# Negated means in GpSimd's normalisation, 64-token tiles in the attention weighting, keys ahead of the feed-forward output

## What was changed

GpSimd negates all means of a strip in one small operation of its own and then normalises with (add, multiply) where it had (subtract, multiply). The weighting `weigh` works on two tiles of 64 tokens where it had four of 32. In step 0 of a strip TensorE makes two thirds of the next strip's keys ahead of the feed-forward output, and ScalarE stores the first third ahead of it.

```diff
 # TensorE, weigh(n, p)
-                for part in range(4):
-                    tok_ = slice(32 * part, 32 * part + 32)
+                for half in range(2):
+                    tok_ = slice(64 * half, 64 * half + 64)
                     mm(pv[tok_, at:at + NH * VC], probs[0:C, p % 2, NH, tok_],
-                       vrest[:, 2 * p + part // 2, :, :].rearrange("p i d -> p (i d)"),
-                       start=True, stop=False, skip_group_check=True, tile_position=(0, 32 * part))
+                       vrest[:, 2 * p + half, :, :].rearrange("p i d -> p (i d)"),
+                       start=True, stop=False, skip_group_check=True, tile_position=(0, 64 * half))
                 for i in range(NH):
-                    for part in range(4):
-                        tok_ = slice(32 * part, 32 * part + 32)
+                    for half in range(2):
+                        tok_ = slice(64 * half, 64 * half + 64)
                         last = mm(pv[tok_, at + i * VC:at + (i + 1) * VC],
-                                  probs[:, p % 2, i, tok_], vmain[:, 2 * p + part // 2, i, :],
+                                  probs[:, p % 2, i, tok_], vmain[:, 2 * p + half, i, :],
                                   start=False, stop=True, skip_group_check=True,
-                                  tile_position=(0, 32 * part))
+                                  tile_position=(0, 64 * half))
 # TensorE, strip(n, par, on)
                     if p == 0:
+                        if ahead:
+                            make_keys(n + 1, 0)
+                            make_keys(n + 1, 1)
                         if b2:
                             pe.wait_ge(exp_ready.sem, exp_ready.at(n, 2))
                             output(n - 2, 0)
                             output(n - 2, 1)
-                        if ahead:
-                            make_keys(n + 1, 0)
-                            make_keys(n + 1, 1)
 # ScalarE, strip(n, on, par)
                     if p == 0:
+                        if ahead:
+                            store_keys(n + 1, 0)
                         if b2:
                             output(n - 2, 0)
                             output(n - 2, 1)
                         if ahead:
-                            store_keys(n + 1, 0)
                             store_keys(n + 1, 1)
 # GpSimd
+            def negate_means(step, at):
+                pool.wait_ge(root.sem, root.at(at, 1))
+                pool.sem_inc(gate, 1)
+                P.tensor_scalar(neg_mean[:, :], mv_xs[:, :, 0], -1.0, 0.0, ALU.mult, ALU.add
+                                ).then_inc(mean_ready.sem, 1)
+                pool.wait_ge(mean_ready.sem, mean_ready.at(step, 1))
+                pool.sem_inc(gate, 1)
             def normalise_x(n):
-                pool.wait_ge(root.sem, root.at(n - 2, 1))
-                pool.sem_inc(gate, 1)
                 for t in range(XT):
-                    last = P.tensor_scalar(x_new[:, t, 0:C], x_new[:, t, 0:C], mv_xs[0:XP, t, 0:1],
-                                           rs_y[0:XP, AT_X + t:AT_X + t + 1], ALU.subtract, ALU.mult)
+                    last = P.tensor_scalar(x_new[:, t, 0:C], x_new[:, t, 0:C], neg_mean[0:XP, t:t + 1],
+                                           rs_y[0:XP, AT_X + t:AT_X + t + 1], ALU.add, ALU.mult)
                 last.then_inc(x_normed.sem, 1)
             def normalise_stream(n):
-                pool.wait_ge(root.sem, root.at(n + 2 + (n == N - 2), 1))
-                pool.sem_inc(gate, 1)
...
                 for t in range(TILES):
-                    last = P.tensor_scalar(xn2[:, t, 0:C], x2[:, t, :], mv_xs[:, XT + t, 0:1],
-                                           rs_y[:, AT_S + t:AT_S + t + 1], ALU.subtract, ALU.mult)
+                    last = P.tensor_scalar(xn2[:, t, 0:C], x2[:, t, :], neg_mean[:, XT + t:XT + t + 1],
+                                           rs_y[:, AT_S + t:AT_S + t + 1], ALU.add, ALU.mult)
             def strip(n, on):
...
+                negate_means(n, n)
+                if on.x2:
                     normalise_x(n + 2)
                 if on.b2:
                     normalise_stream(n - 2)
```

More of the change, by code:

```diff
@@ L226, in build @@
         power = sb("power", [128, TILES])
+        neg_mean = sb("neg_mean", [128, XT + TILES])
         h16c = sb("h16c", [128, 4, 512], F16)
@@ L349, in build @@
         root = signal("root", 1)
+        mean_ready = signal("mean_ready", 1)
         xn2_ready = signal("xn2_ready", 1)
@@ L2068, in setup @@
             def setup():
-                for sig in (halo_x, halo_k, xt_ready, xn2_ready, xn2_summed, root_c, yc_biased, xc_ready,
+                for sig in (halo_x, halo_k, xt_ready, mean_ready, xn2_ready, xn2_summed, root_c, yc_biased, xc_ready,
                             hc_quant_pool):
@@ L2197, in _ @@
                 strip(n, stage(n))
+            negate_means(N, N + 1)
             normalise_stream(N - 2)
```

## The computation

```python
# layer 0
x = x + _L0_conv_ref(_ln_c(x), ...)      # 6 heads of 16; windows of 8x8 queries over 12x12 = 144 keys
    attn = softmax(einsum('bqd,bkd->bqk', qs, ks) + rel_pos_emb(qs, ...))
    out  = einsum('bqk,bkd->bqd', attn, vs)            # the weighting
t = t + _L0_ffn_ref(_ln_t(t), ...)       # 96 -> 384 -> 96, rounded to 5 exponent, 2 mantissa bits
# layer 1
x = x + _L1_conv_ref(_ln_c(x), ...)      # cosine similarity to 4 centres, gather, mix
t = t + _L1_ffn_ref(_ln_t(t), ...)

def _ln_c(v, eps=1e-6):
    m = jnp.mean(v, axis=1, keepdims=True)
    s = jnp.var(v, axis=1, keepdims=True)
    return (v - m) / jnp.sqrt(s + eps)
```

## The kernel as it stood

| what | before |
|---|---|
| time, median of 3 (lowest, highest) | 1049.15 us (1047.81, 1058.58) |
| the profiled execution: time, span of its slowest core | 1053.84 us, 1051.5 us (core 2) |
| spans of the 8 cores | 1023.4 to 1051.5 us |
| granted TensorE clock, mean of core 2 | 0.919 |
| busy in the span: PE, PEld, DVE, ACT, POOL | 868.0, 680.3, 760.3, 556.7, 390.3 us |
| busy from 450 to 500 us: PE, PEld, DVE, ACT, POOL | 44.61, 35.96, 38.01, 25.93, 18.78 us |
| chain that ended last | PE 60%, DVE 18%, issue 11%, ACT 5%, POOL 1% |

### Profiler output for the unedited kernel

One profiled execution on the slowest core, in us unless ns is written; L12 is line 12 of the kernel. 1 busy time (PEld: TensorE's weight loads), 2 busy tenths in 40 slices (PEclk: granted clock), 3 DMA queues, 4 the chain that ended last, 5 costly groups with the idle time before them and its releaser, 6 DMA issues.

```text
span 1051.5 us, 49027 instructions; the slowest of 8 cores (1023.4 to 1051.5 us)
## 1 busy us (share of the span) xinstructions
PE 868.0 (83%) x20469; PEld 680.3 (65%) x20469; DVE 760.3 (72%) x2548; ACT 556.7 (53%) x1119; POOL 390.3 (37%) x626
## 2 busy tenths in 40 slices
PE   4798988989879998889889998898886895667664
PEld 3476767777767777777677776777775884334333
DVE  5544768677776867768786786876777596899993
ACT  2333453646546463645646455463553572578776
POOL 1212233442525254242634425352022000377776
PEclk9779999999998999999999999999996996778765
DMA  8534424345252535344243352423208020022211
GB/s 226 97 64 65 83 55 82 64 91 106 52 110 50 99 67 91 89 69 111 50 111 77 78 115 46 103 48 94 69 29 272 31 92 2 1 90 92 83 69 61
DMA packets 113572, 86.33 MB, mean 82 GB/s; under 512 B 88754, under 2 KB 98802, under 8 KB 113130
## 3 DMA queue, kind: packets, MB, share of 16 engines
q1 hardware_dynamic: 113354, 83.20, 35.5%
HBM read 46.77 MB, written 26.43 MB: 70 GB/s over the span
## 4 chain that ended last, share of the span: by engine, by line
PE 60%; DVE 18%; issue 11%; ACT 5%; SPq 3%; DMA 2%; POOL 1%; ACTq 0%; DVEq 0%; POOLq 0%
PE scores_x L745 9%; PE flipped L764 8%; PE bank L724 7%; PE pv L790 4%; PE pv L784 3%; PE misc L817 3%; PE bank L693 3%; SPq L440 3%; PE bank L702 3%; PE bank L727 3%; DVE z8c L1939 2%; PE flipped L943 2%; DVE z L1939 2%; PE bank L682 2%; PE flipped L954 2%
## 5 line engine op out<-in xcount | busy, mean ns | idle before, releaser
L1679 DVE TENSOR_REDUCE maxes<-scores_x 128x6 f32<-128x864 f32 x128 | 133.5, 1043 | 63.9 <-PE scores_x L745 63.7
L2087 POOL TENSOR_SCALAR x_new<-x_new,mv_xs,rs_y 120x96 f32<-120x96 f32 x126 | 86.2, 699 | 249.2 <-DVE rs_y L1537 249.2
L745 PE MATMUL scores_x<-keys,queries 64*64 64x144 f32 x3072 | 131.6, 298 | 23.5 <-DVE shifted L1687 11.6
L1261 ACT ACTIVATE probs<-flipped 128x512 f32<-128x512 f32 x128 | 76.7, 600 | 110.6 <-PE flipped L767 109.7
L724 PE MATMUL bank<-xt,wq 97*32 97x64 f32 x3072 | 120.5, 230 | 17.4 <-issue 10.5
L764 PE MATMUL flipped<-ident,shifted 128*128 128x128 f32 x768 | 130.1, 288 | 1.5 <-issue 1.4
L727 PE MATMUL bank<-xr,wq 97*32 97x64 f32 x3072 | 121.6, 230 | 11.6 <-issue 11.3
L745 PEld LDWEIGHTS scores_x<-keys,queries 64*64 64x64 f32 x3072 | 94.8, 136 | 49.1 <-issue 43.3
L1258 ACT ACTIVATE probs<-flipped 128x384 f32<-128x384 f32 x128 | 62.4, 488 | 114.6 <-PE flipped L764 109.0
L724 PEld LDWEIGHTS bank<-xt,wq 97*32 97x32 f32 x3072 | 99.6, 116 | 34.8 <-issue 33.7
L1687 DVE TENSOR_TENSOR shifted<-scores_x,maxes 128x768 f32<-128x768 f32 x128 | 121.3, 948 | 0.0
(11 more groups left out here) (241 smaller groups left out, 1895.6 us busy)
## 6 DMA issues: line engine op xcount, KB each, us to landing
vmain<-v_kept SPq DMA_DIRECT2D x96, 102.0 KB, 2.4
v_kept<-v_new SPq DMA_DIRECT2D x17, 430.3 KB
x_new<-x_dram SPq DMA_DIRECT2D x16, 409.2 KB, 4.0
xn_kept<-xn SPq DMA_DIRECT2D x16, 388.0 KB, 3.5
x_tok<-tok_dram SPq DMA_DIRECT2D x16, 384.0 KB, 3.7
x_kept<-x SPq DMA_DIRECT2D x16, 384.0 KB
keys<-kst SPq DMA_DIRECT2D x96, 53.2 KB
queries<-xn_kept SPq DMA_DIRECT2D x13, 388.0 KB, 4.9
```

The costliest lines, as they stand in the source:

```text
L745: last = mm(score[e][64 * j:64 * j + 64, g * NKEY:(g + 1) * NKEY], queries[64 * e:64 * e + 64, par, g, w, :], keys[64 * e:64 * e + 64, g, ...
L1261: run(probs[:, p % 2, NG:NH + 1, :].rearrange("p i n -> p (i n)"), flipped[:, 1, :], ACT.Exp).then_inc(exp_ready.sem, 1)
L1679: V.tensor_reduce(maxes[:, p % 2, :, :], sc, AX.X, ALU.max).then_inc(max_ready.sem, 1)
L2087: last = P.tensor_scalar(x_new[:, t, 0:C], x_new[:, t, 0:C], mv_xs[0:XP, t, 0:1], rs_y[0:XP, AT_X + t:AT_X + t + 1], ALU.subtract, ALU.mult)
```

## Timing with the edit

New time over old: 0.972, so faster.

| what | before | after |
|---|---|---|
| time, median (lowest to highest) | 1051.78 us (1047.81 to 1058.58, 4 runs) | 1022.98 us (1020.05 to 1025.96, 4 runs) |
| ratio of after to before | | 0.972, 95% interval 0.966 to 0.978 |
| span of the slowest core in the profile | 1051.5 us (core 2) | 1022.1 us (core 0) |
| the strips on that core, from VectorE's first subtraction of the maxima from the scores to its last | 65.5 to 776.6 us, 711 us | 66.6 to 744.0 us, 677 us |
| from there to the end | 275 us | 278 us |

The kernel became 2.8% faster.

What follows compares the result with a forecast made beforehand. The prediction took TensorE to bound the strips (44.6 of 50 us busy), its order setting the end. Its terms, 12 - 7 - 8 - 2, made about -5 us, so 1044 us, range 1022 to 1060.

Steps and rivals of the forecast that it cites:

- no measurable change as the likeliest case: Whole kernel: time within 1% of before, chance 0.42, against 0.36 for faster and 0.22 for slower by over 1%.
- Half the instructions don't load half the columns.: Weighting in the strips: wider tiles add 15 to 20 us of TensorE, some 12 of it reaching the end.
- Fewer products give back 7 us of issue idle.: Ahead of the weighting: PE idles about 14 us for issue; 3,584 of 20,469 products gone give back 7.
- The keys fill the 0.90 us before the feed-forward output, worth some 8 us.: Feed-forward output, 14 strips: keys lasting 1.42 us fill TensorE's 0.90 us wait for the exponential; 7 to 12, say 8.
- GpSimd's normalisation is off the path in the strips.: In the strips nobody waits for GpSimd's normalisation, so its change there was given no gain.
- The 2 us expected from its eight operations behind the last strip: Chain behind the last strip: GpSimd's eight operations of 5.44 us give back perhaps 2, if add and multiply are faster.
- The stated best case: Weighting on TensorE: if issue of instructions alone sets the pace, it halves and the time is near 1022 us.

## Review

### Why the prediction was only partly right

The forecast was 1044 us with no measurable change as the likeliest case (0.42; faster by over 1% had 0.36); 1022.98 us was measured, at the edge of the stated range of 1022 to 1060. The range reached so far down only for a case whose mechanism didn't come true, so that the time lies inside it is luck. The main cause of the gain is that TensorE had been waiting for its own instructions, which come in transfers of 256. With tiles of 64 tokens its queue has 35,001 instructions in place of 42,169, and its idle time for issue between 100 and 700 us fell to 4.8 us a core, from 28.7 in the trace of before and 34.2 in a second trace of the same TensorE program (that of the kernel with only GpSimd's operations changed). With that wait gone, the keys ahead of the output could save their time too: the tiles alone gave 0.985, the keys alone 1.002, both together 0.970.

- **"Half the instructions don't load half the columns."** It was forecast that the weighting would cost TensorE 15 to 20 us more, because a pair of 64-column tiles would take 53 to 57 ns where four of 32 took 40 to 44. The direction was right and the size too small: the main products were busy 107.8 us instead of 83.0, 25 us more, and the pair takes 58 ns against 40. The forecast had its pace from single loads, 110 ns at 32 columns, 134 at 64 and 191 at 128, which make about 0.84 ns a column; 138 ns was measured for the new one. The page *TensorE: Matmul & The Clock Gate* of the Trainium skill has P / 1.2 ns for P columns under "LDWEIGHTS", which is 0.83 ns a column, and the traces agree.
- **Fewer products give back 7 us of issue idle.** This is the step that failed. It took the idle ahead of one line, the weighting's main products, about 14 us, and gave back half of it for half the instructions. But the idle belonged to no line. It fell on whatever stood at one place of each block of 256 instructions, so it had to be counted over all lines, 28.7 us in 600. And it doesn't shrink in proportion to the count. Before, TensorE lost 185 us over eight cores on the 450 blocks that it worked off in under 4 us, and 3 us on the 336 that took over 5. The wider tiles made the instructions both fewer and slower, so only 106 blocks under 4 us were left (3.9 us in the median, against 3.5), and 24 of the 28.7 us went. That the weighting costs more time and has fewer instructions were booked as two terms of opposite sign; they work together.
- **The keys fill the 0.90 us before the feed-forward output, worth some 8 us.** Near for the whole change, by a condition that the forecast didn't see. Alone, the new order took away the whole wait of 12.7 us and gained nothing measurable (ratio 1.002, 0.996 to 1.007); issue idle was 39.2 us with it, 5 to 10 more than in the two traces of the old order. Beside the tiles it brought the ratio from 0.985 to 0.970, 15 us by the midpoints of two intervals that touch, and 11 us by the medians, 1034.26 and 1023.33 us.
- **GpSimd's normalisation is off the path in the strips.** Right: with its operations 39% shorter and all else as before the ratio was 1.000 (0.995 to 1.005). The 2 us expected from its eight operations behind the last strip can't be told from nothing in that interval. On the slowest cores those eight fell from 5.44 to 3.53 us, and the transfer behind them took 9.70 us in place of 8.40.
- **The stated best case, "if issue of instructions alone sets the pace, the weighting halves and the time is near 1022".** The time came out by luck. That TensorE's supply of instructions matters was right in it, but the weighting didn't halve: it got 25 us longer, and the gain came from idle time at the blocks' ends.

In sum, in the mean of the eight cores the strips went from 694 to 671 us. PE idled 55 of 600 us before, which makes 64 of 694, and 21 of 600 after, which makes 24 of 671: about 40 us less idle, 17 us more busy.

What stays open: that the idle is a wait for instructions rests on its place in the block, on the transfers, and on which blocks it meets. A kernel with the old number of instructions on the wider tiles wasn't tried, so how much is owed to fewer instructions and how much to slower ones is open. With only the product with the last 16 keys on wider tiles, 1,024 instructions went, but TensorE was busy 8 us more, and the ratio was 0.994 with an interval up to 1.000.

### What to carry to other kernels

Where TensorE runs many small products, add up its idle "for issue" over all lines and look whether it comes back at a fixed distance in instructions; if so, count instructions as a cost of their own. Wider tiles can then win although they make TensorE busier. And a change of order that removes a visible wait can give nothing as long as TensorE waits for instructions, so try it again once that is mended.

### What the runs showed of the hardware

- TensorE's instructions came in transfers of 16,384 bytes, one for 256 instructions, of 1.1 us each. After a gap it went on 1.42 us behind the end of such a transfer. Before the change, 185 of the 226 us lost over eight cores fell on blocks that it worked off in under 4 us.
- GpSimd's tensor_scalar of 120 x 96 f32 took 699 ns with (subtract, multiply) and 426 ns with (add, multiply).
- A load of 32 f32 columns came each 10 ns with four tiles side by side, one of 64 each 29 ns with two: 40 against 58 ns for 128 columns.
- Where products on tiles of 32 columns followed products on tiles of 64, the first of them started 181 ns behind the last wide one; with 32 behind 32 columns it was 67 ns, with 64 behind 64 it was 81 ns (medians of two cores).
